# Final layer norm of a graph and expert kernel: normalisation on ScalarE, root refinement on GpSimd, two whole-group passes on VectorE

### What is the reference?

```
x = x + gnn(layernorm(x))            # two hops of a sparse product over 206250 edges, 6250 x 256
t = layernorm(x)
moe = sum of the top 2 of 16 experts (256 -> 512 -> 256), weighted by a softmax
y = t + moe
x = x + (y - mean(y)) / sqrt(var(y) + 1e-5) * gamma + beta
```

### What was edited?

ScalarE writes `y * (1/sd) + (-mean/sd)` for each tile from PSUM to SBUF; the scale and the bias of each row come from GpSimd, which refines the inverse root in six small steps. VectorE keeps the statistics and the reciprocal, then multiplies a whole group by gamma and adds `G` to it, and these two passes over a group stand behind the statistics of the next one. ScalarE issues the store of a group after the activations of the next. The bank set is free when ScalarE's activations are done.

```diff
+            for g, (i, n) in enumerate(FGS):                       # GpSimd
+                r = LASTR if i == W - 1 else P
+                v, a, t, scale, bias = (tok_small[g % 2][0:r, k, 0:n] for k in (0, 2, 3, 4, 5))
+                pool.wait_ge(root_known, g + 1)
+                wait(pool, mix_used, g - 1)
+                pool.tensor_tensor(t, a, a, ALU.mult)
+                pool.drain()
+                pool.tensor_tensor(t, t, v, ALU.mult)
+                pool.drain()
+                pool.tensor_scalar(t, t, -0.5, 1.5, ALU.mult, ALU.add)
+                pool.drain()
+                pool.tensor_tensor(scale, a, t, ALU.mult)
+                pool.drain()
+                pool.tensor_tensor(bias, tok_mv[g % 2][0:r, 0:n, 0], scale, ALU.mult)
+                pool.drain()
+                pool.tensor_scalar(bias, bias, -1.0, None, ALU.mult).then_inc(mix_scaled, 1)
...
+            for g, (i, n) in enumerate(FGS):                       # ScalarE
...
+                act.activation(small_[0:r, 1, 0:n], small_[0:r, 0, 0:n], ACT.Sqrt).then_inc(sd_known, 1)
+                act.wait_ge(mix_scaled, g + 1)
+                for m in range(n):
+                    last = act.activation(z_t[g % 2][0:r, m, :], mix_at(g, m, r), ACT.Identity, scale=small_[0:r, 4, m:m + 1],
+                                          bias=small_[0:r, 5, m:m + 1])
+                last.then_inc(mix_used, 1)
+                if g > 0:
+                    mix_store(g - 1)
+            mix_store(len(FGS) - 1)
...
-                for m in range(n):                                 # VectorE
-                    last = dve.scalar_tensor_tensor(out=z_t[g % 2][0:r, m, :], in0=mix_at(g, m, r), scalar=mv[0:r, m, 0:1],
-                                                    in1=gamma_sb[0:r, :], op0=ALU.subtract, op1=ALU.mult)
...
-                for m in range(n):
-                    last = dve.scalar_tensor_tensor(out=o_t[u][0:r, m, :], in0=z_t[g % 2][0:r, m, :], scalar=small_[0:r, 4, m:m + 1],
-                                                    in1=G[0:r, i + m, :], op0=ALU.mult, op1=ALU.add)
-                last.then_inc(out_ready, 1)
...
+            def mix_times(g):
...
+                dve.wait_ge(mix_used, g + 1)
+                wait(dve, stored[u], 16 * (g // FR))
+                dve.tensor_tensor(o_t[u][0:r, 0:n, :], z_t[g % 2][0:r, 0:n, :], over(gamma_sb[0:r, :], 0, [[0, n], [1, D]]), ALU.mult)
+
+            def mix_add(g):
...
+                dve.drain()
+                dve.tensor_tensor(o_t[u][0:r, 0:n, :], o_t[u][0:r, 0:n, :], G[0:r, i:i + n, :], ALU.add).then_inc(out_ready, 1)
+
+            for g in range(len(FGS)):
+                mix_measure(g)
+                if g > 0:
+                    mix_times(g - 1)
+                mix_root(g)
+                if g > 0:
+                    mix_add(g - 1)
+            mix_times(len(FGS) - 1)
+            mix_add(len(FGS) - 1)
```

More of the change, by code:

```diff
@@ L439, in build @@
         sd_known = sem("sd_known")
+        root_known = sem("root_known")
+        mix_scaled = sem("mix_scaled")
         mix_used = sem("mix_used")
@@ L833, in _, with mix_store @@
                     keep_xs(s + 2)
-            for g, (i, n) in enumerate(FGS):
+            def mix_store(g):
+                i, n = FGS[g]
                 r = LASTR if i == W - 1 else P
-                act.wait_ge(var_known, g + 1)
-                act.activation(tok_small[g % 2][0:r, 1, 0:n], tok_small[g % 2][0:r, 0, 0:n], ACT.Sqrt).then_inc(sd_known, 1)
                 act.wait_ge(out_ready, g + 1)
@@ L844, in _ @@
                     act.dma_start(rows_of(out, i, n), o_t[g % FR][:, 0:n, :]).then_inc(stored[g % FR], 16)
+            for g, (i, n) in enumerate(FGS):
+                r = LASTR if i == W - 1 else P
+                small_ = tok_small[g % 2]
+                act.wait_ge(var_known, g + 1)
+                act.activation(small_[0:r, 1, 0:n], small_[0:r, 0, 0:n], ACT.Sqrt).then_inc(sd_known, 1)
[7 more added lines that the diff above has]
+            mix_store(len(FGS) - 1)
         @block.vector
@@ L1192, in _, with mix_measure @@
                     add_bias(s // 8, beta_sb)
[L1195 to L1198, removed]
+            def mix_measure(g):
+                i, n = FGS[g]
+                r = LASTR if i == W - 1 else P
+                mv = tok_mv[g % 2]
                 dve.drain()
@@ L1203, in _ @@
                 dve.drain()
+                wait(dve, mix_scaled, g - 1)
                 for m in range(n):
@@ L1206, in _ @@
                 dve.drain()
[L1207 to L1214, removed]
@@ L1226, in _ @@
-                dve.drain()
-                wait(dve, stored[u], 16 * (g // FR))
-                for m in range(n):
-                    last = dve.scalar_tensor_tensor(out=o_t[u][0:r, m, :], in0=z_t[g % 2][0:r, m, :], scalar=small_[0:r, 4, m:m + 1],
-                                                    in1=G[0:r, i + m, :], op0=ALU.mult, op1=ALU.add)
-                last.then_inc(out_ready, 1)
+                dve.tensor_scalar(tok_small[g % 2][0:r, 0, 0:n], mv[0:r, 0:n, 1], EPS, None, ALU.add).then_inc(var_known, 1)
@@ new lines, in mix_root @@
+            def mix_root(g):
+                i, n = FGS[g]
+                r = LASTR if i == W - 1 else P
+                dve.wait_ge(sd_known, g + 1)
+                dve.reciprocal(tok_small[g % 2][0:r, 2, 0:n], tok_small[g % 2][0:r, 1, 0:n]).then_inc(root_known, 1)
+            def mix_times(g):
+                i, n = FGS[g]
+                u, r = g % FR, (LASTR if i == W - 1 else P)
+                dve.wait_ge(mix_used, g + 1)
+                wait(dve, stored[u], 16 * (g // FR))
+                dve.tensor_tensor(o_t[u][0:r, 0:n, :], z_t[g % 2][0:r, 0:n, :], over(gamma_sb[0:r, :], 0, [[0, n], [1, D]]), ALU.mult)
```

### What does the profiler show before the change?

How to read it: one execution, slowest core, us unless ns; L and a number is a source line. 1 busy time by engine, 2 the same in 40 slices (tenths; PEclk the granted TensorE clock), 3 DMA queues, 4 the chain that set the end, 5 groups by cost and what they waited for, 6 DMA issues and landing times.

```text
span 3053.1 us, 36099 instructions
## 1 busy us (share of the span) xinstructions
PE 2758.8 (90%) x11084; PEld 1930.2 (63%) x11084; DVE 1291.0 (42%) x3118; ACT 371.2 (12%) x977; POOL 1770.8 (58%) x1835
## 2 busy tenths in 40 slices
PE   3997777789899999999999999999899968999986
PEld 1475555556556665565555554444588868999974
DVE  7566434444455555333444333300253332343338
ACT  2600000000000000000000000000253323333320
POOL 4777777777777777777777777771032232332210
PEclk9998888889999999999999999999999989999988
DMA  9797655555665665656655663222665547888864
GB/s 277 152 314 233 209 191 175 167 180 175 204 197 178 205 197 172 212 172 193 176 171 174 190 186 87 88 80 62 214 185 172 168 119 240 246 248 248 248 216 170
DMA packets 485920, 571.69 MB, mean 187 GB/s; under 512 B 92312, under 2 KB 390501, under 8 KB 485442
## 3 DMA queue, kind: packets, MB, share of 16 engines
q1 hardware_dynamic: 232680, 366.61, 38.8%
q10 hardware_dynamic: 190954, 174.10, 18.7%
q0 software_dynamic: 62096, 28.66, 3.7%
HBM read 372.78 MB, written 200.57 MB: 188 GB/s over the span
## 4 chain that ended last, share of the span: by engine, by line
PE 87%; issue 5%; DVE 4%; DVEq 2%; DMA 1%; ACTq 0%; ACT 0%; SPq 0%; POOL 0%; POOLq 0%
PE row L1288 35%; PE row L1291 17%; PE col L1314 9%; PE col L1301 9%; PE row L1394 7%; PE col L1403 6%; PE row L1251 2%; PE eq L1385 1%; PE row L1343 1%; DVEq L1221 0%; DVE room L1229 0%; DVE stats L1202 0%; DVE room L1032 0%; DMA room<-adj 0%; DMA base_row<-in_dst 0%
## 5 line engine op out<-in xcount | busy, mean ns | idle before, releaser
L666 POOL DMA_INDIRECT adj<-tot_all,idx_all x1612 | 1553.4, 964 | 519.4 <-issue 490.9
L1288 PE MATMUL row<-room 128*128 128x512 f32 x2352 | 1058.0, 611 | 129.5 <-issue 128.9
L1288 PEld LDWEIGHTS row<-room 128*128 128x128 f32 x2352 | 460.1, 197 | 702.6 <-issue 700.7
L1291 PE MATMUL row<-room 128*128 128x256 f32 x2450 | 538.5, 380 | 4.3 <-DMA room<-adj 4.3
L1291 PEld LDWEIGHTS row<-room 128*128 128x128 f32 x2450 | 466.6, 190 | 89.3 <-issue 28.0
L1032 DVE TENSOR_TENSOR room<-row,room 128x256 f32<-128x256 f32 x49 | 20.8, 425 | 990.8 <-PE row L1291 990.8
L682 POOL DMA_INDIRECT moe_out<-room x113 | 120.5, 1067 | 323.7 <-DVE room L1189 319.7
L1314 PE MATMUL col<-room 128*128 128x256 f32 x1254 | 286.7, 386 | 8.2 <-DMA room<-adj 7.5
L676 POOL DMA_INDIRECT slot_in<-room,pos_t x98 | 95.4, 974 | 340.6 <-DVE pos_t L1128 318.4
L1301 PE MATMUL col<-room 128*128 128x256 f32 x1196 | 266.8, 381 | 15.8 <-DVE room L1032 15.8
L1042 DVE TENSOR_TENSOR G<-col,G 128x512 f32<-128x512 f32 x234 | 161.6, 691 | 281.0 <-PE col L1314 147.5
(11 more groups left out here) (179 smaller groups left out, 1627.5 us busy)
## 6 DMA issues: line engine op xcount, KB each, us to landing
room<-adj SPq DMA_DIRECT2D x422, 448.0 KB, 4.4
adj<-zeros ACTq DMA_DIRECT2D x45, 3136.0 KB, 14.7
room<-in_L_ffn_w SPq DMA_DIRECT2D x109, 512.0 KB, 4.5
adj<-tot_all,idx_all POOLq DMA_INDIRECT x1612
room<-adj SPq DMA_DIRECT2D x159, 128.0 KB, 3.0
room<-adj SPq DMA_DIRECT2D x45, 384.0 KB, 3.4
room<-slot_in SPq DMA_DIRECT2D x113, 129.0 KB, 3.6
room<-in_L_ffn_b SPq DMA_DIRECT2D x113, 128.0 KB, 4.3
```

The costliest lines, as they stand in the source:

```text
L666: pool.indirect_dma_start(adj[:, :], bass.IndirectOffsetOnAxis(ap=idx_all[:, col:col + 1], axis=0), tot_all[:, col:col + 1], None).then_in ...
L1288: last = pe.matmul(row_bank[w % 2][:, :].rearrange("p (h d) -> p h d", h=2), block_, yz(s), start=(s == 0), stop=(s == W - 1))
L1291: last = pe.matmul(row_bank[w % 2][:, D:2 * D], block_, yz(s)[:, 1, :], start=(s == 0), stop=(s == W - 1))
```

### How long did it take before?

| What | Value |
| --- | --- |
| median of 3 runs | 3056.23 us |
| profiled execution | 3054.96 us, span 3053.1 us |
| first mix of the last stage; last store issued | 2960.02 us; 3050.37 us |
| busy over the span | PE 90%, POOL 58%, DVE 42%, ACT 12% |
| 2984.6 to 2993.7 us | DVE 8.41 of 9.10 us, PE 7.63 us, PE clock 1.00, 290 GB/s |
| 2993.7 to 3002.8 us | DVE 8.41 of 9.10 us, PE 5.41 us, PE clock 0.78, 274 GB/s |
| 3012.0 to 3039.3 us | DVE 25.22 of 27.30 us, PE 16.17 us, PE clock 0.88, 87 GB/s |
| 3039.3 to 3053.1 us | DVE 9.68 of 13.80 us, PE 0.95 us |
| ScalarE's copy of 128x256 from PSUM (at 2947.04 us) | 0.39 us |

### Did it help?

Run time stayed within half a per cent, up by 0.36%.

The kernel takes 3066.47 us after the change (median of 7 runs, 3061.89 to 3068.75) against 3056.16 us before (7 runs): a ratio of 1.0036, with a 95% interval of 1.0024 to 1.0048. It became slower by about 10 us.

What follows compares the result with a forecast made beforehand. VectorE was taken to set the pace before, the bank round after: 1.5 us less a group, 9 us over six groups, minus 4 us at start and end, nets about 5 us: 3051 us, between 3044 and 3058 us.

Steps and rivals of the forecast that it cites:

- VectorE's saving: Final layer norm, six-tile groups: VectorE needs about 6.8 us a group instead of 9.12 us, 2.3 us less.
- The round of the banks: Final layer norm: mix, statistics, product, reciprocal, GpSimd and ScalarE take 15.2 us for two groups, 7.6 us each.
- the strongest way to the other side: TensorE's mixes all at slow clock, about 10.4 us each: kernel 3064 us; slower by over 0.2% had chance 0.15.
- the rival: Every mix at slow clock: round 20.4 us, 10.2 us a group, kernel 3064 us; chance of slower 0.15.
- What start and end give back: Longer start and the last group's unhidden GpSimd and ScalarE steps in the final layer norm give back 4 us.
- a later bank: Start of the final layer norm: group 4 waits some 2.6 us more for its bank.

Runs made afterwards that it cites:

- the three edits together: Changed kernel plus early dummy GpSimd steps, a PSUM operand in the last pass (output lacks x + beta) and dummy TensorE products: 3050.64 us, ratio 0.999.

### Why was the prediction wrong?

The forecast was 3051 us, about 5 us faster; measured were 3066.47 us, about 10 us slower. Below, a mix is TensorE's sum of the two halves of a group in PSUM, the stage runs from the first mix to the end of the span, and a round is the time from one mix into a bank set to the next mix into it, in which two groups pass. Of the 15 us between forecast and result 8.6 us lie at the start and the end of the stage (put at a loss of 4 us, measured 12.6 us) and 6.4 us in its middle (put at a gain of 9 us, measured 2.6 us).

**The main cause is GpSimd's part of the change.** With the six root steps put back on VectorE and everything else of the change kept, the kernel took 3053.22 us: 13.3 us less than with the change, and as long as before it. GpSimd cost in two ways. Between its first and its second root step it stood still for 9.41 us, which delayed the first six-tile mix from 16.7 to 23.3 us into the stage; with dummy steps that take this stall while the loads are still under way, the stage went from 103.1 to 95.4 us. And in nearly every group its second step waited for VectorE's whole-group addition, up to 1.53 us in place of 0.20 us; with one operand of that addition in PSUM (the output then leaves out x + beta) the step was short again and the stage took 95.1 us, in part because the mixes spent less time at half clock.

**What held.** VectorE's saving was sized well: whole-group passes were put at 1.75 us and took 1.76 and 1.80 us, and a group for whose mix VectorE had not to wait was put at 6.8 us and took 6.70 us. That the saving would not arrive in full, because the banks now come free only after GpSimd and ScalarE, was also right: after the change VectorE waited 13.7 us in all for three of the six-tile mixes.

**The round of the banks was too short in the sum: 15.2 us for two groups; measured were 19.29 us in one round and 18.19 us in the next.** In the first of them the mix that was put at 5.3 us, full clock, took 8.18 us; GpSimd, put at 2.3 us by a guess, took 3.33 us; ScalarE was put at 2.5 us and took 2.98 us up to the next mix. The middle of the stage, from the first six-tile statistics to the last group's, was to gain 9 us and gained 2.6 us (61.4 to 58.8 us).

**The half clock stood in the prediction as the strongest way to the other side, and was left out of the sum.** That step failed by its logic: the new round leaves TensorE idle for 3.1 to 5.7 us before every second mix, and in the trace before the change all three gaps of 3.7 us had half clock behind them, two from the first pair of records (1.19 us, not 0.67 us) and one from the third (1.06 us). Two of the three:

```profile
3000.37 1.19 PE L1424 MATMUL row<-room,ident 128*128 128x256 f32 x2 [3.69 <-DVE room L1216]
...
3018.61 0.67 PE L1424 MATMUL row<-room,ident 128*128 128x256 f32 x2 [3.70 <-DVE room L1216]
...
3019.78 1.06 PE L1424 MATMUL row<-room,ident 128*128 128x256 f32 x2
```

It was no case of its own but a term of the round. With dummy products in the gaps every six-tile mix ran at full clock, the round took 16.6 us and the stage 96.0 us, 7 us less. With the root steps back on VectorE some mixes still ran at half clock, one of them for 7.14 us in all, but VectorE waited only 0.20 us for it: the clock costs where the mix is on the path, and GpSimd's steps in the round put it there. The slow clock did not hit every mix, as the rival had it (10.2 us a group), but every second one. By the forecast's own terms the rival comes to about 3067 us (six groups 6.5 us longer, 4 us at start and end), not 3064 us. That this is close to the measured time is chance: the groups took 9.6 and 9.1 us, and start and end lost three times as much. The Trainium skill ("TensorE: Matmul & The Clock Gate", section "HAM oscillation — how this bites in real kernels") describes this pattern, short bursts with waits between them (there for DMA) that bring the half clock back each time; the trace agrees, with a granted clock of 0.50 in the first 5.1 us behind the gap of 3.8 us.

**What start and end give back was put at 4 us and is 12.6 us** (6.9 and 5.7 us). For the start the prediction had a later bank, 2.6 us, and put a stall at nothing, for no row of the kernel before shows GpSimd with a drained step behind its scatters. The stall is what was lost there: with it taken early the first six-tile mix started 16.5 us into the stage, about where it did before (16.7 us), though a faster second mix helped; with the root steps on VectorE it was 17.4 us. For the end the prediction had the right mechanism, steps of GpSimd and ScalarE with nothing beside them, at too small a size (1.4 us): the time from the last group's statistics to the end went from 7.0 to 12.8 us.

**Why the second root step waits.** The wait ends with VectorE's addition within 0.06 us, the step is 0.46, 0.98 and 1.53 us long beside additions over 512, 1024 and 1536 elements, and the wait goes away when one of the addition's operands is in PSUM. The Trainium skill ("SBUF — State Buffer", section "Who interferes with whom") states that a VectorE instruction with two SBUF inputs and a GpSimd instruction that reads SBUF share one read interface, and that the later of the two waits until the first has ended; the runs here agree. The order in the change makes this sure to happen: VectorE starts the addition right behind the reciprocal that lets GpSimd go.

**What stays open.** The stall of 9.41 us comes between GpSimd's first two steps with a drain between them behind its scatters; whether the drain or the second step stands, and what it waits for, no run shows. And the three costs were not quite additive: without all of them the stage was 84.7 us, 18.3 us less, where they took 22.6 us one by one; there the dummy products themselves set the pace.

### What carries over to other kernels?

Before work goes to an idle engine, add up the whole round that now passes through it: which buffer comes free later, and what the engine that waits for that buffer does in the gap. A guess for an engine's small steps needs a row in which that engine does such steps in the same place: behind its DMA work, and beside what the other engines do then. And when the fast pass of one engine is issued right behind the event that frees another, look whether the two use the same way into SBUF.

### What did the runs show of the hardware?

- Between GpSimd's first two small steps behind its indirect DMAs, with a drain between them, 9.40 or 9.41 us passed in every profile that has them (six kernels), whether the first came at once behind the last scatter or some 10 us later; ahead of the scatters it was 0.15 us.
- A small GpSimd product of 0.20 us took 0.46, 0.98 or 1.53 us beside a VectorE addition of 512, 1024 or 1536 elements with both inputs in SBUF, until that ended, and 0.20 us beside the same addition with one input in PSUM.
- TensorE gaps of 3.8 and 5.7 us were each followed by a mix that began at half clock. With the PSUM operand the mix behind a gap of 3.79 us began at full clock (0.67 us for the first pair) and fell to half clock from the third pair on (1.06 us). The length of the gap alone did not settle it: with the root steps on VectorE half clock came behind a gap of 2.72 us (first pair 1.19 us), and with the three edits together a gap of 3.00 us was followed by full clock (0.67 us, then 0.59).
- ScalarE's scaled pass over 128x256 from PSUM took 0.56 us and followed another every 0.45 us, where its plain copy of that size took 0.39 us.
